# A time-mix kernel: token mixes and their difference on VectorE, the first norm's root ahead of the decay's tanh, zero rows written in small steps

## The diff under test

The difference xx goes from GpSimd to VectorE. A mix was three instructions: ScalarE added the learned mu, GpSimd multiplied by xx, GpSimd added x. Now VectorE does the first two in one instruction, reading PSUM, and GpSimd adds x. The first norm's root is taken in step 10 rather than 11, ahead of the decay's tanh (step 11), and its use in step 12 rather than 11. The zero rows were 11 writes of up to 1920 rows and one of the spare rows, issued by SyncE in one go ahead of the second chunk's v; they are now 31 of up to 640 rows and that one, issued by ScalarE: 12 in steps of the first stage A, 20 over the passes of chunk 0.

```diff
--- before.py
+++ after.py
@@ -299,9 +299,11 @@
             (wo_raw[:, :, C], per_chan(ln_g)),
             (wo_raw[:, :, C + 1], per_chan(ln_b)),
         ]
-        FQ = 15
+        FQ = 5
         FILL = FQ * P
         FILLS = -(-NSLOT // FILL) + 1
+        FILL_SLOTS = [1, 3, 5, 6, 8, 10, 12, 14, 16, 19, 21, 24]
+        LATER_FILLS = FILLS - len(FILL_SLOTS)
         assert NSLOT % FQ == 0
 
         AT = {"x0": 0, "x1": 1, "hid": 2, "mw0": 5, "mw1": 6, "mk0": 7, "mk1": 8, "mv0": 9, "mv1": 10, "dw": 11,
@@ -314,9 +316,11 @@
         NAB = NA // 2
         assert NA % 2 == 0
         MIXES = ["w", "k", "v", "r"]
+        DVE_MIXES = ('w', 'k', 'v', 'r')
+        NSHORT = len(DVE_MIXES) * NH
         XM_OF = {"w": 0, "k": 1, "v": 2, "r": 0}
 
-        C_AT = {"turn": 6, "stat1": 9, "root1": 11, "norm1": 11, "back": 14, "wo0": 17, "z0": 18, "wo1": 19,
+        C_AT = {"turn": 6, "stat1": 9, "root1": 10, "norm1": 12, "back": 14, "wo0": 17, "z0": 18, "wo1": 19,
                 "z1": 20, "stat2": 21, "root2": 22, "norm2": 23, "x1T": 25, "gate": 27, "top": 28, "ratio": 28,
                 "count": 30, "place": 30, "scatter": 31}
         NCF = 10
@@ -388,16 +392,6 @@
             sp.dma_start(x_tok[:], x_rows[TC:2 * TC, :].rearrange("(q p) c -> p q c", p=P)).then_inc(x_loaded, 16)
             stack_v(0, 0)
 
-            sp.wait_ge(s_zero, 1)
-            for row in range(0, NSLOT, FILL):
-                n = min(FILL, NSLOT - row)
-                rows = xe_dram[row:row + n, :]
-                sp.dma_start(rows.rearrange("(p q) c -> p q c", q=FQ),
-                             zeros[0:n // FQ, None, 0:C + FIELDS].to_broadcast([n // FQ, FQ, C + FIELDS])
-                             ).then_inc(s_fill, 16)
-
-            sp.dma_start(sums[0:SPARE, :].rearrange("(p q) c -> p q c", p=P),
-                         zeros[:, None, 0:C].to_broadcast([P, SPARE // P, C])).then_inc(s_fill, 16)
             chunk_io(0, 0, True, False)
             chunk_io(1, 1, True, True)
             chunk_io(2, 0, True, True)
@@ -681,6 +675,22 @@
 
                     dve.tensor_scalar(keep_now[:, par:par + 1], keep[:, bass.ds(i, 1)], 1.0, None, ALU.mult
                                       ).then_inc(keep_set, 1)
+                if s == AT["x1"] + 1:
+                    wait_drained(dve, i, "x0")
+                    wait_drained(dve, i, "x1")
+                    dve.wait_ge(x_moved, stage_value(i, 1, 1))
+                    wait_from(dve, a_full, stage_value(i, NA, 0))
+                    dve.tensor_tensor(xx[:], xT[:, :, 0:TC], xT[:, :, 1:TC + 1], ALU.subtract).then_inc(xx_done, 1)
+                for f, n in enumerate(DVE_MIXES):
+                    for h in range(NH):
+                        if s == AT[f"m{n}{h}"] + 1:
+
+                            dve.wait_ge(xx_done, stage_value(i, 1, 1))
+                            dve.wait_ge(a_full, stage_value(i, NA, FA[f"m{n}{h}"] + 1))
+                            wait_from(dve, mixed, stage_value(i, MIX * NH, 0))
+                            dve.scalar_tensor_tensor(xm[:, XM_OF[n], h, :], pa_of(f"m{n}{h}"), mu[:, f, h:h + 1],
+                                                     xx[:, h, :], ALU.add, ALU.mult
+                                                     ).then_inc(drained_sem(f"m{n}{h}"), 1)
                 if s == AT["hid"] + LATER["hid"]:
                     dve.wait_ge(hid_split, stage_value(i, 1, 1))
                     dve.tensor_tensor(hid_parts[:, 1, :], pa_of("hid"), hid_parts[:, 0, :].bitcast(F32), ALU.subtract
@@ -817,7 +827,23 @@
             def drain(i, name):
                 act.wait_ge(a_full, stage_value(i, NA, FA[name] + 1))
 
+            def fill(k):
+
+                if k == 0:
+                    act.wait_ge(s_zero, 1)
+                row = k * FILL
+                if row < NSLOT:
+                    n = min(FILL, NSLOT - row)
+                    act.dma_start(xe_dram[row:row + n, :].rearrange("(p q) c -> p q c", q=FQ),
+                                  zeros[0:n // FQ, None, 0:C + FIELDS].to_broadcast([n // FQ, FQ, C + FIELDS])
+                                  ).then_inc(s_fill, 16)
+                elif k == FILLS - 1:
+                    act.dma_start(sums[0:SPARE, :].rearrange("(p q) c -> p q c", p=P),
+                                  zeros[:, None, 0:C].to_broadcast([P, SPARE // P, C])).then_inc(s_fill, 16)
+
             def stage_a(i, par, s):
+                if isinstance(i, int) and i == 0 and s in FILL_SLOTS:
+                    fill(FILL_SLOTS.index(s))
                 if isinstance(i, int) and i == 0 and s == SLOTS - 1:
                     set_start(0, 0, 0)
                 if s == 0:
@@ -840,7 +866,7 @@
                     act.activation(hid_parts[:, 0, :], pa_of("hid"), ACT.Copy).then_inc(hid_split, 1)
                 for f, n in enumerate(MIXES):
                     for h in range(NH):
-                        if s == AT[f"m{n}{h}"]:
+                        if s == AT[f"m{n}{h}"] and n not in DVE_MIXES:
                             drain(i, f"m{n}{h}")
                             if n == "r":
                                 act.wait_ge(a_full, stage_value(i, NA, FA["dw"] + 1))
@@ -943,6 +969,9 @@
             def body(i, par, do_a, do_c):
                 for p in range(NPAIR):
                     q = p // 2
+                    if isinstance(i, int) and i == 0:
+                        for k in range(p * LATER_FILLS // NPAIR, (p + 1) * LATER_FILLS // NPAIR):
+                            fill(len(FILL_SLOTS) + k)
                     if p == LAG - 1 and do_c:
                         keep_y(i - 1, 1)
                     if p == LAG + 2 * QH:
@@ -1015,19 +1044,15 @@
 
             def stage_a(i, par, s):
                 if s == AT["x1"] + 1:
-                    wait_drained(pool, i, "x0")
-                    wait_drained(pool, i, "x1")
-                    pool.wait_ge(x_moved, stage_value(i, 1, 1))
-                    wait_from(pool, a_full, stage_value(i, NA, 0))
-                    pool.tensor_tensor(xx[:], xT[:, :, 0:TC], xT[:, :, 1:TC + 1], ALU.subtract).then_inc(xx_done, 1)
                     pool.wait_ge(xx_done, stage_value(i, 1, 1))
                 for f, n in enumerate(MIXES):
                     for h in range(NH):
                         if s == AT[f"m{n}{h}"] + 1:
                             wait_drained(pool, i, f"m{n}{h}")
                             m = xm[:, XM_OF[n], h, :]
-                            pool.tensor_tensor(m, m, xx[:, h, :], ALU.mult).then_inc(weighed, 1)
-                            pool.wait_ge(weighed, stage_value(i, MIX * NH, f * NH + h + 1))
+                            if n not in DVE_MIXES:
+                                pool.tensor_tensor(m, m, xx[:, h, :], ALU.mult).then_inc(weighed, 1)
+                                pool.wait_ge(weighed, stage_value(i, MIX * NH - NSHORT, f * NH + h + 1 - NSHORT))
                             pool.tensor_tensor(m, m, xT[:, h, 1:TC + 1], ALU.add).then_inc(mixed, 1)
                 for h in range(NH):
                     if s == AT[f"R{h}"] + 1:
```

## What the kernel has to compute

```python
# x: 2 x 4096 x 256 f32; C = 256, 16 heads of 16
xx = shift_by_one_token(x) - x
m = tanh((x + xx * maa_x) @ maa_w1)          # 4 groups of 32
mw, mk, mv, mr = einsum('btfd,fdc->fbtc', m, maa_w2)
xw = x + xx * (maa_w + mw)                   # and xk, xv, xr likewise
r, k, v = xr @ W_r, xk @ W_k, xv @ W_v
w = exp(-exp(decay + tanh(xw @ decay_w1) @ decay_w2))
# per head and token: y = r (S + u k v); S = w S + k v
x1 = layernorm(x + (layernorm(y) * ln_g + ln_b) @ W_o)
# mixture of 32 experts, the 2 best for each token, 615 rows for each expert
x2 = layernorm(x1 + experts(x1))
```

## Baseline

| | |
|---|---|
| median of 3 runs | 2443.09 us (2440.51 to 2443.49) |
| the profiled execution: time, span | 2441.57 us, 2439.8 us |
| busy share of the span, PE / DVE / ACT / POOL | 79% / 70% / 45% / 61% |
| busy from 555 to 640 us (85 us): PE / DVE / ACT / POOL | 64.44 / 71.48 / 37.85 / 69.03 us |
| DMA share, 35 to 120 us and 120 to 215 us | 0.84, 0.55 |
| DMA share, 300 to 385 us | 0.15 |

### Profiler output for the unedited kernel

The page is one execution under the profiler, slowest core; times in us unless marked ns, Lnnn a source line. Parts: engine busy times, 40 slices in busy tenths (PEclk is TensorE's granted clock), DMA queues, the critical chain, the costliest instruction groups (busy, mean ns, idle before and its releaser), DMA issues. The chain is left out here.

```text
span 2439.8 us, 35469 instructions
## 1 busy us (share of the span) xinstructions
PE 1939.1 (79%) x11174; PEld 1413.2 (58%) x11174; DVE 1714.3 (70%) x2917; ACT 1101.0 (45%) x1983; POOL 1493.3 (61%) x1034
## 2 busy tenths in 40 slices
PE   4747777776777677768786449999999999999990
PEld 2323333333433343334332249999999999999990
DVE  2859779788987897888889536666566666666645
ACT  2314434443444344444443335555555555555546
POOL 4737877788778877877887414444444444444440
PEclk9969889888898898888987669999999999999995
DMA  2971112111211111111111035544555544444538
GB/s 63 230 158 44 35 44 62 35 43 43 61 30 47 41 57 26 49 40 56 26 38 49 28 96 121 121 118 117 119 122 132 129 116 115 123 118 117 117 63 277
DMA packets 172521, 208.99 MB, mean 86 GB/s; under 512 B 12476, under 2 KB 152160, under 8 KB 172448
## 3 DMA queue, kind: packets, MB, share of 16 engines
q1 hardware_dynamic: 133200, 164.29, 24.3%
q0 software_dynamic: 28672, 34.78, 8.3%
q10 hardware_dynamic: 10576, 9.13, 1.1%
HBM read 118.65 MB, written 75.53 MB: 80 GB/s over the span
## 5 line engine op out<-in xcount | busy, mean ns | idle before, releaser
L797 DVE TENSOR_TENSOR_SCAN S<-wT,S,vb 128x512 f32<-128x512 f32 x512 | 625.0, 1262 | 0.0
L1045 POOL TENSOR_TENSOR prod<-S,rT 128x2048 f32<-128x2048 f32 x128 | 535.4, 4189 | 128.6 <-DVE S L797 125.5
L1263 PE MATMUL up<-x_parts,w_parts 128*128 128x308 f32 x3072 | 464.0, 307 | 1.5 <-DVE x_parts L1374 1.5
L1279 PE MATMUL down<-w_parts,h_parts 128*128 128x256 f32 (+1 forms) x3840 | 464.6, 282 | 0.0
L1279 PEld LDWEIGHTS down<-w_parts,h_parts 128*128 128x128 f32 (+1 forms) x3840 | 459.1, 184 | 2.6
L1263 PEld LDWEIGHTS up<-x_parts,w_parts 128*128 128x128 f32 x3072 | 439.2, 189 | 2.1 <-issue 1.8
L1336 POOL TENSOR_TENSOR ye<-ye,weight 128x256 f32<-128x256 f32 (+1 forms) x160 | 210.6, 1316 | 369.0 <-DVE ye L1426 369.0
L790 DVE TENSOR_TENSOR vb<-vb,kT 128x512 f32<-128x512 f32 x512 | 327.6, 685 | 92.7 <-PE vb L577 91.5
L1314 ACT ACTIVATE h_full<-up,b_now 128x616 f32<-128x616 f32 x256 | 198.6, 776 | 427.5 <-PE up L1263 426.6
L1344 POOL DMA_INDIRECT sums<-ye,sum_at x160 | 284.9, 1781 | 150.6 <-POOL ye L1336 140.0
L1417 DVE TENSOR_TENSOR h_parts<-h_full,h_parts 128x616 fp32r<-128x616 f32 x256 | 212.0, 828 | 197.9 <-ACT h_parts L1314 197.5
(11 more groups left out here) (172 smaller groups left out, 2421.8 us busy)
## 6 DMA issues: line engine op xcount, KB each, us to landing
w_raw<-in_L_ffn_w_dram SPq DMA_DIRECT2D x64, 1024.0 KB, 8.9
expert_in_rows<-y_tok SPq DMA_DIRECT2D x10, 1957.5 KB, 28.2
xe<-expert_in_rows SPq DMA_DIRECT2D x32, 522.0 KB
v_stack<-v_parts SPq DMA_DIRECT2D x64, 256.0 KB, 4.5
x_tok<-in_L_attn_x_dram SPq DMA_DIRECT2D x16, 512.0 KB, 3.5
x_res<-in_L_attn_x_dram SPq DMA_DIRECT2D x16, 512.0 KB, 3.6
sums<-x_row SPq DMA_DIRECT2D x16, 512.0 KB, 2.9
rows<-sums SPq DMA_DIRECT2D x16, 512.0 KB, 6.2
```

Of the source, the lines that this page charges most:

```text
L797: dve.tensor_tensor_scan(line[:, 1:TC + 1], wT[:, par, half, :], vb[:, p % 2, g, :], line[:, 0:1], ALU.mult, ALU.add).then_inc(scanned, 1)
L1045: pool.tensor_tensor(prod[:, q % 2], S[:, q % RING, :, 0:TC], rT[:, par, half, None, :].to_broadcast([P, QUAD, TC]), ALU.mult).then_inc(pr ...
L1263: last = pe.matmul(up[:, f % 2, half, 0:HC], w1_parts[:, par, wp, k, f * P:(f + 1) * P], x_parts[:, par, xp, k, half * HC:(half + 1) * HC] ...
L1279: last = pe.matmul(down[0:m, (par * TILES + t) % 2, 0:C], h_parts[:, hp, f, t * P:t * P + m], w2_parts[:, par, wp, f, :], start=(f, n) == ...
```

## Timing with the edit

New time over old: 0.974, so faster.

The changed kernel took 2378.85 us (median of 4 runs, 2377.55 to 2382.85) against 2443.29 us (4 runs): ratio 0.974, 95% interval 0.9723 to 0.9757, so 64.4 us or 2.6% less. The forecast was 2365 us, range 2325 to 2405.

A forecast was written before the change was run, and what follows sets the result against it. VectorE was taken to set the pace in the time mix's 16 chunks, its idle time being what could be won. Gains of 42 + 28 + 8 = 78 us gave about 2365 us, range 2325 to 2405.

The forecast's parts named there:

- The two waits go: VectorE, each chunk: idle before the reciprocal (6.6 us) and before the products (4.1 us), both from GpSimd's queue, would be won.
- The step for the products: Time mix: GpSimd, 12.1 us a chunk lighter, makes key mixes some 6 us sooner, ending the products' 4.1 us wait for TensorE.
- The step for the root: ScalarE: the root stands behind the decay's tanh, which waits for GpSimd's late mixes; taking it first wins 6.6 us a chunk.
- The price on VectorE: Each chunk: eight mixes and a difference add 6.7 us of work, plus 1.0 us waiting on the mix matmuls.
- the net per chunk: Time mix: 6.6 + 4.1 us of waits won, less 6.7 us work and 1.0 us waiting, leaves 3.0 us.
- With the root first, the reciprocal should find it ready: VectorE's reciprocal, each chunk: with the root ahead of the tanh, its 6.6 us wait would go.
- Fourteen chunks at 3.0 us: Time mix: the net gain of 3.0 us a chunk, counted over 14 chunks, about 42 us.
- The zero rows, 28 us: Second chunk's first product waited 29.82 us for TensorE, its stacked v queued behind zero writes; pacing them returns 28 us.
- The first chunk's serial start, 8 us: First chunk's start: shorter mixes return perhaps 12 us, less a few to the zero writes sharing it, 8 us.
- the 12 us for the shorter mixes: First chunk's serial start: shorter mixes return perhaps 12 us, before the cost of the zero writes.
- The way to slower: VectorE's mix-matmul waits exceed allowance by 3 us, products' wait stays, zero rows delay first v: 2472 us; slower 0.06.

## Afterwards

### Why the prediction was right, and where its sum was not

**The main cause, shown.** About half of the 64.4 us is the way the zero rows are written: by itself it took the kernel from 2443.2 to 2412.7 us. The other half is GpSimd's queue made shorter, at a price on VectorE; a steady chunk (chunks 2 to 13) went from 82.01 to 79.15 us. VectorE had waited twice a chunk, for the first norm's root and for TensorE's products. Both waits were slack ahead of one late event: TensorE's key projection, which stood still for GpSimd's key mixes. It started 35.0 us after the start of VectorE's chunk before the change and 30.5 us after it (means of these twelve chunks). With GpSimd's multiplication left out of a kernel with the new zero rows and the early root, and nothing added elsewhere, a chunk fell from 82.99 to 75.89 us. With the zero rows, and mixes and difference on VectorE, but the root left in its old place, the kernel took 20.2 us less than with the zero rows alone; moving the root ahead then gave 13.7 us more.

**The two waits go: right, one of them for another reason.** They were sized at 6.6 and 4.1 us a chunk; both are gone in the changed kernel, with 0.0 us before the reciprocal and 0.9 us in 950 us before the products. The step for the products holds: the key mixes were to come some 6 us sooner, and the key projection came 4.5 us sooner on average. The step for the root does not: its wait was put down to the decay's tanh, which waits for GpSimd's late mixes, but the tanh came no sooner. It started 28.1 us after the chunk's start before, 28.6 us in the changed kernel, and 29.0 us with mixes and difference on VectorE and the root in its old place (means of chunks 2 to 13), and yet the root's wait was down from 6.8 to 1.2 us a chunk. The difference and six mixes stand ahead of the reciprocal in VectorE's list, so that VectorE comes to it some 6 us later and spends on them the time in which it had waited. What holds the tanh there was not tried.

**The price on VectorE: right in sum, and partly by luck.** It was put at 6.7 us of work and 1.0 us of waiting for the mix matmuls, 7.7 us together. VectorE's busy time rose by 6.1 us a chunk (68.7 to 74.8), less than the 7.1 us to which eight mixes of 737 ns and a difference of 1225 ns add up, which the overlap of neighbouring instructions would explain (in the changed kernel a product starts at 133.66 us while the instruction before it, begun at 133.60 us, has 0.08 us left to run). Its new waits were 1.9 us for the mix matmuls and 0.3 us ahead of the difference. So work was put too high and waiting too low, and the net per chunk was 2.87 us against 3.0 forecast. The Trainium skill, in "GPSIMD Engine Reference", section "Engine selection", gives two-input elementwise work on GpSimd as about twice as slow as on VectorE. The rows come near it: 1916 against 1225 ns for the same difference (1.6 times), and 1274 ns for GpSimd's multiplication against 737 ns for the mix on VectorE, which adds mu as well and reads PSUM (1.7 times).

**"With the root first, the reciprocal should find it ready", 6.6 us: credited to the wrong part.** The reciprocal did find it ready, but that alone won nothing. The early root with the new zero rows, the mixes where they were, made the kernel 18 us slower than the zero rows alone (2412.7 to 2430.7 us). The reciprocal's wait fell from 78.5 to 9.7 us, and the products' rose from 49.7 to 128.2 us, since the key projection still started 35.0 us after the chunk's start. The forecast's sum held because the change relieved GpSimd as well; for the root alone it would have given 6.6 us over 13 chunks, 86 us less than 2412.7 us, and been 104 us too low.

**Fourteen chunks at 3.0 us: the count was wrong.** Twelve steady chunks gave 34.4 us. In chunks 0 and 1 VectorE has the new work and little waiting to give back: its busy time rose by 6.5 and 6.1 us, its idle time fell by 2.5 and 1.8 us. Chunk 0 has no norm of an earlier chunk to wait for, and in chunk 1, from its first product, VectorE's main waits before were only these (timeline of the kernel before):
```profile
187.43 0.18 DVE L707 RECIPROCAL rstd<-rstd 128x4 f32<-128x4 f32 x1 [0.40 <-ACT rstd L899]
...
198.07 1.30 DVE L790 TENSOR_TENSOR vb<-vb,kT 128x512 f32<-128x512 f32 x2 [3.39 <-PE vb L577]
```
They lost 3.9 and 4.2 us. From chunk 14 to the experts 2.6 us came back, so the 42 us forecast were 28.9 us. That GpSimd has no scatters yet at the head of chunk 1 would explain its small waits; it was not tried by itself.

**The zero rows, 28 us: right.** The wait of 29.95 us ahead of the second chunk's products became 0.06 us. The stacked v was held up already at its issue. Before, SyncE spent 85.01 us issuing the eleven large writes and came to the four transfers of the second chunk's v only at 147.68 us:
```profile
57.39 85.01 SPq L395 DMA_DIRECT2D expert_in_rows<-y_tok  x11
...
147.68 4.88 SPq L361 DMA_DIRECT2D v_stack<-v_parts  x4
```
In the changed kernel it issued them at 108.48 us:
```profile
108.48 3.02 SPq L365 DMA_DIRECT2D v_stack<-v_parts  x4
```
The change made the writes smaller, spread them out and gave them to ScalarE, all at once; which of the three is needed was not tried.

**The first chunk's serial start, 8 us: half of it, 3.6 us.** The term that was mis-sized is the 12 us for the shorter mixes. With the new zero rows alone the start took 69.16 us against 68.23 us, so they cost 0.9 us, and the shorter mixes gave 4.6 us (69.16 to 64.61 us). The decay's projection, which opens the row of projections, started no earlier than before (39.23 against 38.85 us), and the gain began only after it.

**The way to slower did not come.** It feared 4 us a chunk of waiting for the mix matmuls with the products' wait left in place; the rows show 1.9 us a chunk, and 0.9 us in 950 us before the products.

**What the difference does on VectorE.** Back on GpSimd it cost 42 us, though it takes 1.2 us of VectorE's time a chunk: on GpSimd it stands behind eight scatters, and the first mix waits 5.2 us a chunk for it. Here mixes on VectorE paid only with their input made there too.

### What to carry to other kernels

Two waits on one engine can be slack ahead of one late event: before adding them up, ask what the waiting engine would meet next if the first wait were gone, and how much sooner the late event itself will come. Work moved from a late engine to the bounding one can pay, although it lengthens the bounding engine's list, if it stands ahead of a wait and fills it, and the late engine gets faster by it; its inputs must then not come from the late queue. Multiply a steady stage's gain only by the chunks that have the wait.

### What the runs showed of the hardware that was not expected

A wait on TensorE cost more than its length in these rows. Granted clock around the key projection (windows: busy times by engine, PEclk, DMA share, GB/s), with the zero rows alone:
```profile
654.80:658.20 3.40, 3.39 (x8) 1.21 (x10) 2.58 (x3) 0.00 (x0) 3.32 (x3) 0.57 0.00 0
658.20:661.50 3.30, 3.30 (x16) 1.37 (x16) 0.09 (x1) 0.92 (x2) 3.22 (x3) 1.00 0.00 0
```
and with the early root as well:
```profile
658.00:661.70 3.70, 3.70 (x4) 1.17 (x4) 0.00 (x0) 0.00 (x0) 3.54 (x4) 0.50 0.00 0
661.70:666.00 4.30, 4.30 (x16) 1.55 (x16) 0.06 (x1) 3.70 (x10) 4.30 (x2) 0.75 0.00 0
```
In both TensorE had just stood still for 6.32 us, and the projection began near the lower level, 1.2 GHz (0.50 of full speed). Its first four matmuls took 3.42 and 3.78 us; in a chunk of the changed kernel, without that wait and at a granted clock of 1.00, they took 1.98 us. In the second it stayed there for longer: from the projection's start to VectorE's product 7.95 us passed, against 6.60 us. That is a chunk in which the early root lost; how much of its 18 us is this, and why the clock came back later, stays open. The changed kernel has no such wait, and its granted clock over 924 us is 0.92 against 0.88. The Trainium skill, in "TensorE: Matmul & The Clock Gate", section "What's actually happening", says that the default is the throttled level and that activity releases it; these rows agree, with 0.57 and 0.50 behind the standstill and 1.00 and 0.75 in the stretch after.

GpSimd did not slow down beside a busier VectorE: its product of 128x2048 took 4195 ns after and 4189 ns before, over the whole kernel, while VectorE's busy time in 924 us rose from 774 to 873 us. The Trainium skill, in "Perfetto Trace Analysis", section "Optimizing Scalar/DVE Operations", warns that the two share a port to SBUF, so that moving work between them might not help; no run here shows a cost of it.
